# Self-attention: the turned norm's copy behind the scores' subtraction, and weights' high parts and P's copied low part in front of the turned K's copy

## The edit

The diff also renames a constant (`STREAM_ROWS` to `stream_ROWS`, of the same value), which is left out here.

On ScalarE, the weights' high parts and P's copied low part move in front of the copy of the turned K. On VectorE, the copy of the turned norm moves from behind the normalization of the next x to directly behind the subtraction of the scores' maximum.

```diff
@@ scalar, tile(t)
                 if has(t + 1):
                     read_q(t, 1)
 
+                for n in pieces.get(t, ()):
+
+                    stream.high(act, n)
+
+                if has(t - 1):
+                    u = t - 1
+                    act.wait_ge(p_lo, u + 1)
+                    act.activation(p4[u % 2][:, :, 3, :], p4[u % 2][:, :, 1, :], ACT.Copy).then_inc(p_lo2, 1)
+
                 if has(t):
                     u = t
                     wait(act, s_fill, u - 1)
                     read_turned(t, "K", kT[u % 2][:].rearrange("p n k m -> p (n k m)"))
-
-                if has(t - 1):
-                    u = t - 1
-                    act.wait_ge(p_lo, u + 1)
-                    act.activation(p4[u % 2][:, :, 3, :], p4[u % 2][:, :, 1, :], ACT.Copy).then_inc(p_lo2, 1)
-
-                for n in pieces.get(t, ()):
-
-                    stream.high(act, n)
 
                 if has(t + 1):
                     u = t + 1
@@ vector, tile(t)
                                              op0=ALU.mult, op1=ALU.subtract).then_inc(s_sub, 1)
 
+                if later(t + 2):
+                    dve.wait_ge(t_fill, turns.filled(t, 0, "X"))
+                    dve.tensor_copy(nT[:].rearrange("p l d n -> p (l d n)"), bank_t[turns.bank(t, 0, "X")][:, 0:2 * DK * P]).then_inc(t_read, 1)
+
                 if has(t + 1):
                     u = t + 1
                     dve.wait_ge(link_i, u + 1)
@@
                     dve.tensor_scalar(n_x[:], sb_x[:, n + 1, :], n_ag[:, 0:1], n_r[:, 0:1], ALU.subtract, ALU.mult).then_inc(n_xd, 1)
-
-                if later(t + 2):
-                    dve.wait_ge(t_fill, turns.filled(t, 0, "X"))
-                    dve.tensor_copy(nT[:].rearrange("p l d n -> p (l d n)"), bank_t[turns.bank(t, 0, "X")][:, 0:2 * DK * P]).then_inc(t_read, 1)
```

More of the change, by code:

```diff
@@ L36 @@
 ENDS = XKV * XR + 2
-STREAM_ROWS = 10
-AFTER_CROSS = 6 + STREAM_ROWS
+stream_ROWS = 10
+AFTER_CROSS = 6 + stream_ROWS
 class BankCount:
@@ L302, in tile @@
                     if has(j):
-                        if j < STREAM_ROWS:
+                        if j < stream_ROWS:
                             stream.load(sp, 6 + j)
@@ L502, in tile @@
                         ins.then_inc(exp_done, 1)
-                    if has(j) and j < STREAM_ROWS:
+                    if has(j) and j < stream_ROWS:
                         stream.high(act, 6 + j)
```

## The computation

```python
x = x + _L0_attn_ref(_layernorm(x, axis=-1), Wq, bq, Wk, bk, Wv, bv, Wo, bo, key_weights)

# _L0_attn_ref
q = apply_rope(heads(x @ Wq.T + bq)); k = apply_rope(heads(x @ Wk.T + bk)); v = heads(x @ Wv.T + bv)
scores = jnp.einsum('bkgsd,bktd->bkgst', qg, k) * SCALE
scores = scores * key_weights.reshape(1, NUM_KV, GROUP, 1, 1)
scores = jnp.where(causal, scores, -jnp.inf)
a = jax.nn.softmax(scores, axis=-1)
o = jnp.einsum('bkgst,bktd->bkgsd', a, v)
return o @ Wo.T + bo
```

## Where the time went without the edit

| | before |
|---|---|
| median of the runs | 554.08 us |
| the profiled execution: time / span of the slowest core | 553.23 / 551.5 us |
| mean granted TensorE clock of that core | 0.915 |
| busy: PE, DVE, ACT, POOL | 425.8, 364.6, 305.9, 274.9 us |
| TensorE waiting for the turned norm's copy, L1297 | 9.4 us in 3 times, the longest 4.3 |
| ScalarE waiting for the transposes of K ahead of its copy, self-attention | 12.7 us in 6 times |
| ScalarE waiting for staged weights, self-attention | 5.2 us in 4 times |

### One profiled run, no edit

How to read it: one execution, slowest core, us unless ns; L and a number is a source line. 1 busy time by engine, 2 the same in 40 slices (tenths; PEclk the granted TensorE clock), 3 DMA queues, 4 the chain that set the end, 5 groups by cost and what they waited for, 6 DMA issues and landing times. The chain is left out here.

```text
span 551.5 us, 8713 instructions; the slowest of 8 cores (542.9 to 551.5 us)
## 1 busy us (share of the span) xinstructions
PE 425.8 (77%) x3114; PEld 249.1 (45%) x3114; DVE 364.6 (66%) x680; ACT 305.9 (55%) x778; POOL 274.9 (50%) x252
## 2 busy tenths in 40 slices
PE   2473796879988799887996674697987977498994
PEld 0122353544655446544574542245553545254542
DVE  5467869888777886777746458787576763265222
ACT  3351557754767447665735304488685877325440
POOL 1193527945559356492613117667675572205430
PEclk9787899999999899998999689699897989779997
DMA  8834101111101001000000014122122110000001
GB/s 216 206 74 118 60 1 59 60 59 59 59 2 58 22 1 42 5 18 1 9 1 0 1 29 129 61 75 61 58 73 77 54 37 1 10 1 1 0 2 38
DMA packets 18552, 25.35 MB, mean 46 GB/s; under 512 B 2502, under 2 KB 13352, under 8 KB 18364
## 3 DMA queue, kind: packets, MB, share of 16 engines
q1 hardware_dynamic: 18508, 24.78, 16.0%
HBM read 22.97 MB, written 1.80 MB: 45 GB/s over the span
## 5 line engine op out<-in xcount | busy, mean ns | idle before, releaser
L781 PE MATMUL proj<-wkv_hl,c_hl 128*128 128x512 f16 x384 | 99.1, 397 | 27.7 <-DVE v_hl L556 18.4
L781 PEld LDWEIGHTS proj<-wkv_hl,c_hl 128*128 128x128 f16 x384 | 36.3, 100 | 67.5 <-issue 28.9
L378 POOL TENSOR_SCALAR k_ms<-k_ss 128x8 f32<-128x8 f32 x16 | 3.1, 196 | 93.2 <-ACT k_sq L430 92.9
L430 ACT ACTIVATE k_sq<-k_b 128x128 f16<-128x128 f32 x128 | 37.8, 303 | 10.3 <-DVE k_b L567 10.3
L1328 PE MATMUL a_proj<-a_wqkv,nT 128*128 128x512 f16 x144 | 40.8, 426 | 0.0
L441 ACT ACTIVATE late<-turn 128x512 f16<-128x512 f32 x32 | 17.7, 595 | 41.6 <-PE turn L773 41.2
L824 PE MATMUL score<-kT,qT 128*128 128x257 f16 x192 | 28.3, 285 | 13.7 <-DVE kT L562 9.1
L398 POOL TENSOR_TENSOR p_f<-p_f,p_scl 128x1028 f32<-128x1028 f32 x16 | 30.4, 1899 | 16.1 <-DVE p_scl L675 16.1
L1588 POOL TENSOR_TENSOR m_h<-m_hf,m_h 128x512 f16<-128x512 f32 (+1 forms) x18 | 21.2, 1192 | 34.3 <-ACT m_h L1617 34.1
L667 DVE TENSOR_TENSOR k_n<-k_b,k_r 128x1024 f32<-128x1024 f32 x16 | 32.0, 2000 | 8.8 <-POOL k_r L380 8.8
L781 PE MATMUL proj<-wq_hl,nT 128*128 128x512 f16 x96 | 26.6, 436 | 11.7 <-DVE wq_hl L141 5.3
(11 more groups left out here) (251 smaller groups left out, 1135.0 us busy)
## 6 DMA issues: line engine op xcount, KB each, us to landing
c_in<-in_ctx SPq DMA_DIRECT2D x16, 256.0 KB, 2.6
w_stage<-in_a_Wqkv SPq DMA_DIRECT2D x6, 512.0 KB, 3.7
w_stage<-in_Wo SPq DMA_DIRECT2D x4, 512.0 KB, 4.5
w_stage<-in_a_Wo SPq DMA_DIRECT2D x4, 512.0 KB, 5.4
a_v<-v_rows SPq DMA_DIRECT2D x32, 64.0 KB, 2.0
w_stage<-in_Wq SPq DMA_DIRECT2D x3, 512.0 KB, 7.3
biases<-in_bq SPq DMA_DIRECT2D x1, 1024.0 KB, 13.1
v_rows<-a_vhl SPq DMA_DIRECT2D x8, 128.0 KB, 1.8
```

Source lines behind the costliest of these rows:

```text
L430: act.activation(k_sq[:, c, k * XD:(k + 1) * XD], k_b[:, c, k * XD:(k + 1) * XD], ACT.Square, accum_out=k_ss[:, c * XKV + k:c * XKV + k + ...
L781: ins = pe.matmul(out[0:a.shape[-1], 0:b.shape[-1]], a, b, start=(n == 0), stop=(n == len(terms) - 1))
```

## Forecast, written ahead of the run

Eight self-attention units in sequence, each a TensorE-ScalarE-VectorE chain with little slack, were taken as the bound. Unit changes of +0.8, +1.9, +1.7, -0.9, +1.4, -2.1, +0.8 and 0 gave 3.6 us more, put at 3: 557 us, range 550 to 562.

## Timing with the edit

Run time stayed within half a per cent, down by 0.39%.

The kernel became slightly faster: 551.95 us median against 554.14 us, ratio 0.9961 with a 95% interval of 0.9947 to 0.9975. That is 2.2 us less where about 3 us more had been forecast.

A forecast was written before the change was run, and what follows sets the result against it.

The forecast's parts named there:

- both mechanisms: Self-attention: earlier turned norm's copy gains about 2.4 us; turned K's copy, behind the late second weight piece, loses time.
- The step that failed: Self-attention, VectorE: with the norm's copy moved, the addition and all behind it come 0.42 us later.
- the norm's copy holds up TensorE, and can be ready about 2.4 us earlier: Three self-attention units: TensorE idles 2.54 us for the turned norm; copied behind the subtraction, it is ready about 2.4 us earlier.
- all of VectorE's later work comes 0.42 us later, and the second weight piece with it: Self-attention: behind the moved norm's copy, the addition and all later VectorE work come 0.42 us later.
- a later copy of K moves everything behind it: Self-attention: K's copy empties a bank needed by turned Q's second half; Q's copy, 1.4 us later, moves everything behind.
- The forecast's chain: Inside each self-attention unit of 13 to 18 us, work is a chain through TensorE, ScalarE and VectorE with little slack.
- a norm's copy can give back 2.4 us: Self-attention, three units using the turned norm: its copy is ready about 2.4 us earlier, directly behind the scores' subtraction.
- ScalarE's order costs 1.4 to 1.7 us in the steps without a norm's copy: Self-attention steps 2 and 4: K's copy waits for the late second weight piece's high part; +1.7 and +1.4 us.
- the first norm's gain is used up in step 1: Self-attention, second unit: the turned norm's gain is used up and the unit takes 1.9 us more.
- The strongest way to be faster that the forecast saw: Self-attention: weight pieces are there whenever ScalarE asks, in idle time before K's copy; three gains of 2.4 us stay, 547 us.

## Looking back

### Why the prediction was wrong: behind a norm's copy the weight piece came earlier, not later

(A step here is the time from one unit's subtraction of the scores' maximum to the next unit's, as a median over the cores; steps 1, 3 and 5 begin with the copy of the turned norm.)

**Main cause.** The change joins a gain and a loss. Moving the turned norm's copy directly behind the scores' subtraction, without the rest, took the kernel to 549.09 us, ratio 0.9894 (0.9858 to 0.9929), some 6 us less. Changing only ScalarE's order made it slower, 559.35 us, ratio 1.0118. Together 551.95 us, ratio 0.9961. In the self-attention, steps 1 to 7 took 109.3 us before, 102.9 us with the norm's move alone and 106.8 us with both: a gain of 6.4 us, of which ScalarE's order took back 3.9. The forecast had both mechanisms, but took the loss to be larger than the gain. In steps 2 and 4 it had the loss about right. The step that failed concerns steps 1, 3 and 5: there the forecast let the second of the step's two weight pieces, which now stands in front of the copy of the turned K, come 0.42 us later than before, and had these steps change by +1.9, -0.9 and -2.1 us. In fact the load of that piece was issued 1.8 us earlier than before, and they changed by +0.1, -3.1 and -4.5 us. The difference, 6.4 us in the three steps, turned +3 us into -2.2 us.

**That the norm's copy holds up TensorE, and can be ready about 2.4 us earlier: right.** Its start behind the subtraction's fell from 3.09 us (384.53 - 381.44) to 0.61 us (384.12 - 383.51), and TensorE's wait for it from 9.4 us to 1.8 us in sum.

**That all of VectorE's later work comes 0.42 us later, and the second weight piece with it: wrong.** This was the failed step. The copy went from one place ahead of K's low part to another ahead of it, so that low part starts 3.43 us behind the subtraction in both kernels. But its neighbours on GpSimd changed. VectorE, GpSimd and the load in step 3, core 1, before and then after, there with the copy of K:

```profile
384.53 0.42 DVE L1297 COPY nT<-a_turn 128x512 f16<-128x512 f16 x1
384.70 1.05 POOL L1087 TENSOR_TENSOR a_s<-a_s,a_pscl 128x512 f32<-128x512 f32 x1 [3.74 <-DVE a_pscl L1287]
384.87 1.43 DVE L1302 TENSOR_TENSOR a_khl<-a_qkc,a_khl 128x512 f16<-128x512 f32 x1
...
389.05 0.39 SPq L126 DMA_DIRECT2D w_stage<-in_f_Wu  x1
```

```profile
383.51 0.69 DVE L1268 SCALAR_TENSOR_TENSOR a_s<-a_score,a_smax 128x512 f32<-128x512 f32 x1
384.12 0.41 DVE L1274 COPY nT<-a_turn 128x512 f16<-128x512 f16 x1
...
386.94 0.69 DVE L1302 TENSOR_TENSOR a_khl<-a_qkc,a_khl 128x512 f16<-128x512 f32 x1
387.11 1.42 POOL L1087 TENSOR_TENSOR a_s<-a_s,a_pscl 128x512 f32<-128x512 f32 x1 [6.36 <-DVE a_pscl L1291]
387.54 4.48 DVE L141 SCALAR_TENSOR_TENSOR f_wgu<-w_stage,f_wgu 128x704 f16<-128x704 f32 x2
...
389.30 0.39 SPq L126 DMA_DIRECT2D w_stage<-in_f_Wu  x1
...
393.71 1.00 ACT L1105 ACTIVATE a_kT<-a_turn 128x1024 f16<-128x1024 f16 x1
```

The softmax's last small operation (`a_pscl`) releases GpSimd's multiplication. Before, VectorE did the norm's copy at that moment, GpSimd started first, and K's low part took 1.43 us against 1.05 us for the multiplication. After, K's low part starts first and takes 0.69 us, and the multiplication takes 1.42 us. The Trainium skill, "SBUF — State Buffer", section "Who interferes with whom", says that a VectorE instruction with two SBUF inputs contends with a GpSimd instruction that reads SBUF, and that issue order decides which of them blocks; these rows agree. K's low part and the first weights' low part behind it then freed the staging buffer sooner: the next load was issued 5.79 us behind the subtraction (389.30 - 383.51) instead of 7.61 (389.05 - 381.44), where the forecast had 8.03 (7.61 + 0.42). That the norm's copy does this is shown by the runs: with it in its old place the load stood at 7.6 us in either order of ScalarE, with it moved at 5.8 us in either order, on every core; in step 1 it was 7.9 against 6.1 us. That it does so by the order of VectorE and GpSimd is read from these rows alone. K's copy stood at 10.20 us (393.71 - 383.51). The forecast's 17.1 us for this step (18.00 - 0.9), less the 4.4 us that its reckoning had from this copy to the next subtraction, put it at 12.7. (In step 5, of which no rows are shown, it was 10.09 us against 12.5.)

**That a later copy of K moves everything behind it: right where nothing else ended later, wrong in steps 1 and 3.** With the norm's move alone K's copy started 6.7, 8.5 and 8.5 us behind the subtraction in steps 1, 3 and 5, with both parts of the change 10.7, 10.4 and 10.1 us; yet the steps took 15.52, 14.86 and 14.35 us with the one and 15.52, 14.86 and 14.48 us with the other. The forecast's chain ran through TensorE, ScalarE and VectorE and left GpSimd out. Step 3 with the norm's move alone (core 4, its subtraction at 378.98), and then with both (core 1):

```profile
387.45 1.02 ACT L1105 ACTIVATE a_kT<-a_turn 128x1024 f16<-128x1024 f16 x1 [1.46 <-PE a_turn L1321]
...
391.41 2.37 POOL L1082 TENSOR_TENSOR a_qkc<-a_qf,a_rot_q 128x1024 f32<-128x1024 f32 x1
...
393.15 0.66 DVE L1264 TENSOR_SCALAR a_smax<-a_stop 128x16 f32<-128x16 f32 x1
```

```profile
395.94 2.36 POOL L1082 TENSOR_TENSOR a_qkc<-a_qf,a_rot_q 128x1024 f32<-128x1024 f32 x1
...
397.89 0.44 DVE L1264 TENSOR_SCALAR a_smax<-a_stop 128x16 f32<-128x16 f32 x1
```

The small VectorE operation ahead of the subtraction, 0.17 us elsewhere, took 0.66 and 0.44 us here and ended 0.03 us behind GpSimd's last multiplication (393.81 against 393.78, 398.33 against 398.30). With the norm's move alone it ended within 0.05 us of it in steps 1, 3 and 5 on all 8 cores. So GpSimd's list set the end of these steps there, and the delay of K's copy in the whole change fitted under it, but for 0.1 us in step 5. This is read from the coincidences; no run changed GpSimd's list.

**That a norm's copy can give back 2.4 us: too small in steps 3 and 5, too large in step 1.** The norm's move alone took 3.1 and 4.6 us off steps 3 and 5 and nothing off step 1. Part of the time before was spent at half the clock: TensorE idled for 2.54 us in step 3 and its granted clock was 0.91 over the step, in step 5 it was 0.82; after, 0.99 and 1.00 (core 1). (The forecast had 13 to 18 us for every unit; step 5 took 18.98.) In step 5 the six matmuls of a projection took 2.74 us before:

```profile
417.85 0.60 PE L1328 MATMUL a_proj<-biases 2*128 2x512 f16 x1 [2.55 <-DVE nT L1297]
418.39 2.74 PE L1328 MATMUL a_proj<-a_wqkv,nT 128*128 128x512 f16 x6
```

At the full clock, 2.4 GHz, the same six took 1.47 us (step 3 after). The idle time that went took with it the low clock, 1.2 GHz, that had followed it. One core before gives a price for it: there the clock stayed at 1.00 in step 3 behind the same wait of 2.54 us, and the step took 16.41 us instead of the 18.0 to 19.1 of the others. By that core about 1.6 of the 3.1 us of step 3 are the clock's. With ScalarE's order alone changed, step 5 took 15.9 us on the three cores at 1.00 and 18.75 us on the one at 0.82, behind the same wait; by them about 3 of its 4.6 us are the clock's. So the wait without the clock was worth some 1.5 us per step, less than the 2.4 of the forecast, and the clock more than made up for it.

**That ScalarE's order costs 1.4 to 1.7 us in the steps without a norm's copy, because K's copy waits for the second weight piece: right.** Steps 2 and 4 lost 2.3 and 1.5 us against before, and 1.7 and 1.2 us against the norm's move alone. With the norm's move and both weight pieces in front they took 15.98 and 15.95 us, and with the second piece put behind K's copy 14.52 and 14.82 us; that kernel ran in 546.46 us, ratio 0.9854. The copied low part of P, for which the forecast had 0.6 us, added another 0.7 and 0.4 us in these steps (16.70 and 16.38 us with both in front). Without the weights in front of it, it cost more in other steps: ScalarE waited 18.5 us for GpSimd on the core looked at, and the steps together took 105.7 us instead of 102.9.

**That the first norm's gain is used up in step 1: right, but for another reason, and without the loss of 1.9 us.** Step 1 took 15.4 us before and 15.5 us both with the whole change and with the norm's move alone. Already before, the small operation ahead of the subtraction took 0.95 us and ended 0.02 us behind GpSimd's last multiplication (366.94 against 366.92, core 1). GpSimd set this step's length in all three kernels, so there was nothing to gain, and nothing was lost either.

**The strongest way to be faster that the forecast saw, the weight pieces there whenever ScalarE asks for them and 547 us: not what happened.** ScalarE waited 16.3 us for them, and the kernel was faster all the same.

### What to carry to other kernels

An engine's idle time ahead of an operation can be filled only with work whose input is there by then: compare the landing of the DMA, or the end of the producer, with the moment at which the operation is ready. Of the two weight pieces the one that had landed was free in front of K's copy and the other cost more than the idle time it was to fill. For each stretch of the sum, ask of every engine when its list ends, also of one that seems idle enough: a delay costs only what sticks out behind the latest of them. And where a removed wait had slowed the engine's clock or changed who starts first on VectorE and GpSimd, durations from before are too long for the sum; both halves of a joined change are best timed alone.

### What the runs showed of the hardware

A copy of 0.42 us that moved away between two operations changed which of VectorE and GpSimd started first, and with it their durations: 1.43 to 0.69 us on one, 1.05 to 1.42 us on the other. A VectorE operation on 16 elements per partition, 0.17 us elsewhere, took up to 1.41 us when it started during a GpSimd multiplication, and then ended 0.02 to 0.05 us behind it (steps 1, 3 and 5 of the norm's move alone, all cores). And waits of TensorE of about 2.5 us were often, but not always, followed by a stretch at half the clock. Behind the norm's copy before, the granted clock of the step was 0.82 or 0.91 on seven of eight cores in step 3 and 0.82 to 0.90 on all in step 5. With ScalarE's order alone changed, it was 1.00 on one core in step 3 and on three in step 5, behind the same waits. Behind K's copy after, with waits of 2.4 to 3.0 us, it was 0.90 to 0.94 on five cores in step 2 and on four in step 4, and 1.00 on the others.
